# Applying four layer norms on VectorE with one tensor_scalar per graph, in a four-layer graph kernel on one core

## The chip, the core and the metric

The kernel runs on one NeuronCore of a Trainium2 chip. Times are device microseconds of one execution. Lower is better. The engines are TensorE (PE in the rows; its weight loads are PEld), VectorE (DVE), ScalarE (ACT), GpSimd (POOL) and SyncE (SP), which only issues transfers here.

## The reference

64 graphs of 128 nodes with 128 features each pass through four layers. Behind each, the input is added and a layer norm without gain is applied:

```python
def _layernorm(x, axis=-1, eps=1e-05):
    m = jnp.mean(x, axis=axis, keepdims=True)
    v = jnp.var(x, axis=axis, keepdims=True)
    return (x - m) / jnp.sqrt(v + eps)

x = _layernorm(x + _L0_gnn_ref(x, adj, ...))   # gated graph network, three rounds of a GRU cell
x = _layernorm(x + _L1_gnn_ref(x, adj, ...))   # attention, four heads, leaky ReLU, masked softmax
x = _layernorm(x + _L2_gnn_ref(x, adj, ...))   # attention by four edge types
x = _layernorm(x + _L3_gnn_ref(x, adj, ...))   # attention, one head
```

All is float32. The norms are numbered 0 to 3 below.

## The kernel before

The kernel has two parts. Part 1 computes the gated network for pairs of groups of four graphs and leaves `x + result` in SBUF, in `y_all`. Part 2 computes norm 0, the three attentions and norms 1 to 3. This case is about part 2, which starts at about 311 us of the span.

Part 2 works on groups of four graphs (`G = 4`), 16 groups in all. A group has one of four slots `Z`. Time is cut into **beats**: in each beat one new group enters at age 0, and the three before it are at ages 1, 2 and 3 (4 for what is left). So four groups at different stages are in flight. After a first and before a last stretch with only some of the ages, each engine runs a loop over sets of four beats.

What each engine does in a beat, and in which order, is written out by hand: `ACT_ORDER`, `DVE_ORDER`, `POOL_ORDER` and `PE_ORDER` list (age, step, number), and each engine's function `step` turns an entry into a wait and its instructions. An engine never runs a step before the ones listed ahead of it. So a step that is moved or grows holds up all that is listed behind it on its engine.

A layer norm goes through these steps:

- `statistics` (VectorE, L719): four `bn_stats`, one per graph, 128 nodes on the partitions and 128 features along them.
- `moments` (VectorE, L726): four `bn_aggr`, to mean and variance, in `mv`.
- `deviation` (GpSimd, L466 and L468): variance plus eps, then the power of -1/2, to `rstd`.
- `shift` (VectorE, L730): `nmr` = -mean x rstd, for four graphs in one small instruction.
- `normalise` (ScalarE, L562): one activation per graph, `x * rstd + nmr`, with scale and bias read per partition. Norm 0 has a small copy (L558) ahead.

Its result goes to `x13` (norms 0 and 2), `x2` (norm 1) or `x4` (norm 3, from where SyncE stores the group; `x4` is the third of the four score buffers of the slot). TensorE's step `transpose` (L894) waits for it in norms 0 to 2, and GpSimd's `bias` (L476) in norm 0.

Steps of the neighbourhood that the rows below show:

- `scores`, n = 0 to 3 for the heads of the first attention and 5 for the last (TensorE, L914 to L916): three matmuls into PSUM. `scores` 0 and 5 wait for `expand` (VectorE, L749, written to `s_own`); the others wait until VectorE has read the score before out of the same bank.
- `scale` (ScalarE, L593) copies a score times 0.2; `leaky` (VectorE, L769) takes the maximum of both; then `maxima` (VectorE, L773), `subtract` (GpSimd, L482), `exponential` (ScalarE, L596), `transpose_p` (TensorE, L837), `copy_p` (ScalarE, L599), and `mix` or `mix_heads` (TensorE, L938, L928).
- `inverse` (VectorE, L777) and `divide` (VectorE, L788) read what `mix` has left in PSUM.
- `scale_x` 1 to 3 (GpSimd, L472) multiply the transposed features for the edge types, 128x512 each; number 0 is ScalarE's.
- `masks` (VectorE, L736 and L737): five `tensor_scalar` from the integer edge types.

VectorE's order at the beat's end and at its beginning: leaky 3, shift 3, maxima 3, statistics 0, join 1, moments 0, masks 0, join 2, low_rows, shift 0, join 3, leaky 4, maxima 4, expand 1 (of the last attention), inverse 0. In the middle: inverse 1, divide 1, low_rows, shift 1, expand 0; and later inverse 2, shift 2, divide 2, leaky 1.

Of the kernel before, what the change touches and what calls it, by code (L numbers as in the profile page):

```python
# [31 lines left out]
ALU = mybir.AluOpType  # L32
ACT = mybir.ActivationFunctionType
AX = mybir.AxisListType

P = 128
G = 4
# [6 lines left out]
NZ = len(ZS)  # L44


def at(it, per, k):

    return it * per + k
# [24 lines left out]
]  # L74
ACT_ORDER = [
    (3, "copy_values", 1), (1, "copy_p", 2), (1, "exponential", 3), (3, "copy_s", 1), (1, "copy_p", 3),
    (3, "high_rows", 1), (4, "normalise", 3), (0, "normalise", 0), (2, "exponential", 4), (3, "scale", 5),
    (0, "copy_x", 0), (2, "copy_p", 4), (0, "copy_values", 0), (0, "copy_s", 0), (3, "exponential", 5),
    (0, "high_rows", 0), (3, "copy_p", 5), (1, "normalise", 1), (0, "scale", 0), (1, "copy_x", 1),
    (1, "scale_x", 0), (0, "scale", 1), (2, "normalise", 2), (0, "exponential", 0), (0, "scale", 2),  # L80
    (1, "copy_edge", 0), (0, "copy_p", 0), (0, "exponential", 1), (0, "scale", 3), (2, "copy_x", 2),
    (0, "copy_p", 1), (0, "exponential", 2),
]
DVE_ORDER = [
    (0, "statistics", 0), (2, "join", 1), (0, "moments", 0), (0, "masks", 0), (2, "join", 2),
    (3, "low_rows", 1), (0, "shift", 0), (2, "join", 3), (2, "leaky", 4), (2, "maxima", 4), (3, "expand", 1),
    (1, "inverse", 0), (1, "divide", 0), (3, "leaky", 5), (3, "maxima", 5), (1, "statistics", 1),
    (1, "moments", 1), (2, "inverse", 1), (2, "divide", 1), (0, "low_rows", 0), (1, "shift", 1),
    (0, "expand", 0), (2, "statistics", 2), (2, "moments", 2), (0, "leaky", 0), (0, "maxima", 0),
    (3, "inverse", 2), (2, "shift", 2), (3, "divide", 2), (0, "leaky", 1), (0, "maxima", 1),  # L90
    (3, "statistics", 3), (0, "leaky", 2), (3, "moments", 3), (0, "maxima", 2), (0, "leaky", 3),
    (3, "shift", 3), (0, "maxima", 3),
]
PE_ORDER = [
    (1, "transpose_p", 2), (2, "edge_scores", 2), (1, "transpose_p", 3), (3, "transpose_s", 1),
# [9 lines left out]
def program(nc, x, adj, ggnn_w, w_ih, w_hh, b_ih, b_hh, gat_w, gat_b, gat_a, edge_a, one_w, one_a, out):  # L105
# [16 lines left out]
    with ExitStack() as ctx:  # L122
        def sb(name, shape, dt=F32):
            return ctx.enter_context(nc.sbuf_tensor(name, shape, dt))
# [49 lines left out]
        minus_half = sb("minus_half", [P, G])  # L174
        tick = sb("tick", [P, 2 * NZ])
# [8 lines left out]
        mv = sb("mv", [P, NZ, 4, G, 2])  # L184
        ve = sb("ve", [P, NZ, 4, G])
        rstd = sb("rstd", [P, NZ, 4, G])
        nmr = sb("nmr", [P, NZ, 4, G])
        top = sb("top", [P, NZ, U, G])
        rden = sb("rden", [P, NZ, 3, H * G])
        adj_in = typ_in[:, 0:2, :]  # L190
# [41 lines left out]
        x13 = sb("x13", [P, NZ, W])  # L232
        x2 = sb("x2", [P, NZ, G, P + 1])
        x_t = sb("x_t", [P, NZ, W])
        y = sb("y", [P, NZ, W])
# [6 lines left out]
        x4 = score[:, :, 2, :]  # L242
# [50 lines left out]
        ln_dve = sems_z("ln_dve")  # L293
        ln_pool = sems_z("ln_pool")
        x_normed = sems_z("x_normed")
# [18 lines left out]
        out_stored = sems_z("out_stored")  # L314
# [4 lines left out]
        def cols(g):  # L319
            return slice(g * P, (g + 1) * P)  # L320
# [4 lines left out]
        def y2_graph(it, Z, g):  # L325
            return y_all[:, bass.ds(it * (NZ * W) + Z * W + g * P, P)]
# [111 lines left out]
        @block.gpsimd  # L438
        def _(pool):
            nc.gpsimd.memset(ident[:, :], 1.0).then_inc(const_pool, 1)  # L440
            pool.wait_ge(const_pool, 1)
            nc.gpsimd.affine_select(out=ident[:, :], in_=ident[:, :], compare_op=ALU.is_equal, fill=0.0,
                                    base=0, pattern=[[-1, P]], channel_multiplier=1).then_inc(const_pool, 1)
            nc.gpsimd.memset(eps[:, :], EPS)
            nc.gpsimd.memset(minus_half[:, :], -0.5).then_inc(const_pool, 1)


            def turn_step(name, X, l, it):
                if name == "keep":
                    pool.wait_ge(z_ready[X], at(it, L, l + 1))  # L450
                    if l == 0:
                        pool.wait_ge(xt_hi_ready[X], at(it, 1, 1))
                    else:
                        pool.wait_ge(h_new[X], at(it, L, l))
                    old = x_t1 if l == 0 else h_t
                    nc.gpsimd.tensor_tensor(zh[:, X, :], z_g[:, X, :], old[:, X, :], ALU.mult).then_inc(zh_ready[X], 1)  # L456

            part_1_turns(pool, POOL_TURN, turn_step)


            pool.wait_ge(edge_in, 16 * K)

            def step(name, n, Z, it):
                if name == "deviation":
                    pool.wait_ge(ln_dve[Z], at(it, 12, 3 * n + 2))
                    nc.gpsimd.tensor_tensor(ve[:, Z, n, :], mv[:, Z, n, :, 1], eps[:, :], ALU.add).then_inc(ln_pool[Z], 1)  # L466
                    pool.wait_ge(ln_pool[Z], at(it, 8, 2 * n + 1))
                    nc.gpsimd.tensor_tensor(rstd[:, Z, n, :], ve[:, Z, n, :], minus_half[:, :],  # L468
                                            ALU.pow).then_inc(ln_pool[Z], 1)
                elif name == "scale_x":  # L470
                    pool.wait_ge(xt_copied[Z], at(it, 4, 2))
                    nc.gpsimd.tensor_tensor(xs_t[:, Z, n, :], x_t[:, Z, :], edge_a_c[:, n:n + 1].to_broadcast([P, W]),  # L472
                                            ALU.mult).then_inc(xs_ready[Z], 1)
                elif name == "bias":
                    pool.wait_ge(x_normed[Z], at(it, 4, 1))
                    nc.gpsimd.tensor_tensor(g4(y[:, Z, :]), g4(x13[:, Z, :]),  # L476
                                            b_row[:, :].unsqueeze(1).to_broadcast([P, G, P]),
                                            ALU.add).then_inc(y_ready[Z], 1)
                elif name == "subtract":
                    s = g4(score[:, Z, n % H, :])  # L480
                    pool.wait_ge(top_ready[Z], at(it, 2 * U, 2 * n + 2))
                    nc.gpsimd.tensor_tensor(s, s, top[:, Z, n, :].unsqueeze(2).to_broadcast([P, G, P]),  # L482
                                            ALU.subtract).then_inc(sub_ready[Z], 1)
                elif name == "residual":
                    pool.wait_ge(y_ready[Z], at(it, 4, 1))
                    pool.wait_ge(divided[Z], at(it, 4, 2))
                    nc.gpsimd.tensor_tensor(y[:, Z, :], mixed[:, Z, :], y[:, Z, :], ALU.add).then_inc(y_ready[Z], 1)  # L487

            part_2_beats(pool, POOL_ORDER, step)


        @block.scalar
        def _(act):
# [57 lines left out]

            def step(name, n, Z, it):
                b0, b1 = zbank(Z)[:, 0, :], zbank(Z)[:, 1, :]
                if name == "normalise":
                    act.wait_ge(ln_dve[Z], at(it, 12, 3 * n + 3))
                    if n == 0:

                        nc.scalar.copy(tick[:, Z:Z + 1], minus_half[:, 0:1])  # L558
                    for g in range(G):
                        src = y2_graph(it, Z, g) if n == 0 else y[:, Z, cols(g)]  # L560
                        dst = (x13[:, Z, cols(g)], x2[:, Z, g, 0:P], x13[:, Z, cols(g)], x4[:, Z, cols(g)])[n]
                        last = nc.scalar.activation(dst, src, ACT.Identity, bias=nmr[:, Z, n, g:g + 1],  # L562
                                                    scale=rstd[:, Z, n, g:g + 1])
                    last.then_inc(x_normed[Z], 1)
                elif name == "copy_x":
                    act.wait_ge(xt_ready[Z], at(it, 3, n + 1))
                    nc.scalar.copy(x_t[:, Z, :], b0).then_inc(xt_copied[Z], 1)  # L567
                elif name == "copy_values":
# [4 lines left out]
                elif name == "copy_s":  # L573

                    for twice in range(2):
                        last = nc.scalar.copy(s_node[:, Z, twice * LOW:(twice + 1) * LOW].rearrange("p (b q s) -> p b q s", b=2, s=S),
                                              products(Z, n)[:, :, :, VW[n] - S:VW[n]])
                    last.then_inc(f_copied[Z], 1)
                elif name == "high_rows":
                    act.wait_ge(f_ready[Z], at(it, 4, 2 * n + 2))  # L580
                    nc.scalar.activation(s_rows[:, Z, :], b1[0:R, 0:P], ACT.Identity,
                                         bias=c_rows[:, n:n + 1]).then_inc(f_copied[Z], 1)
# [22 lines left out]
        def _(dve):  # L605
            V = nc.vector
# [30 lines left out]
            for h in range(H):  # L637
                head = slice(h * C, (h + 1) * C)
                V.tensor_copy(a_wide[head, h:h + 1], a_src[head, :])
                last = V.tensor_copy(a_wide[head, H + h:H + h + 1], a_dst[head, :])  # L640
# [71 lines left out]
            def step(name, n, Z, it):  # L712
# [7 lines left out]
                    last.then_inc(ln_dve[Z], 1)  # L720
                elif name == "moments":

                    dve.wait_ge(ln_dve[Z], at(it, 12, 3 * n + 1))
                    V.memset(tick[:, NZ + Z:NZ + Z + 1], 0.0)
                    for g in range(G):
                        last = V.bn_aggr(mv[:, Z, n, g, :], stats[:, Z, n, g, :])  # L726
                    last.then_inc(ln_dve[Z], 1)
                elif name == "shift":
                    dve.wait_ge(ln_pool[Z], at(it, 8, 2 * n + 2))
                    V.scalar_tensor_tensor(out=nmr[:, Z, n, :], in0=mv[:, Z, n, :, 0], scalar=-1.0, in1=rstd[:, Z, n, :],  # L730
                                           op0=ALU.mult, op1=ALU.mult).then_inc(ln_dve[Z], 1)
                elif name == "masks":

                    dve.wait_ge(typ_loaded[Z], at(it, 16, 16))
# [247 lines left out]
```

## Time and profile before

| what | value |
|---|---|
| median of 3 runs | 861.01 us (849.76 to 861.54) |
| profiled execution | 852.47 us, its span 850.7 us |
| mean granted TensorE clock | 0.85 of full speed |
| TensorE matmuls, busy | 737.9 us (87%) |
| VectorE, busy | 616.1 us (72%) |
| ScalarE, busy | 548.7 us (64%) |
| GpSimd, busy | 339.1 us (40%) |

The span is the time from the first to the last instruction in the profile. Busy shares are averages over two parts with different limits. The busy share of the transfers (26 GB/s over the span) is small. The granted clock is what the chip's throttle let TensorE have; it goes between two levels, 2.4 and 1.2 GHz.

### The profile page before, as it was taken

How to read it: one execution, taken by the hardware profiler on the slowest of the kernel's cores; microseconds unless marked ns; L12 is line 12 of the kernel's file. 1: busy time of each engine (PE TensorE's matmuls, PEld its weight loads, DVE VectorE, ACT ScalarE, POOL GpSimd, SP SyncE). 2: the span in 40 equal slices, each digit the busy share in tenths (PEclk: the TensorE clock that was granted, in tenths of full speed). 3: DMA queues.
4: the chain of work that ended last, by engine and by line, in shares of the span. 5: the costliest groups of instructions: out<-in, count | busy, mean ns of one | idle time of the engine just before them, and what ended most of it. 6: DMA issues, size and time to landing. Idle time of an engine off the chain costs nothing.

```text
span 850.7 us, 12566 instructions
## 1 busy us (share of the span) xinstructions
PE 737.9 (87%) x3937; PEld 577.3 (68%) x3977; DVE 616.1 (72%) x1669; ACT 548.7 (64%) x1115; POOL 339.1 (40%) x360
## 2 busy tenths in 40 slices
PE   5999999999999955798889889888988888898862
PEld 4777777777777733586677667667767766776751
DVE  4797888878888863256788767677876786776652
ACT  3676767767777644346677767676766686676532
POOL 0121212121222222245556646565665566555421
PEclk9999999999999985568799868898876997787765
DMA  4201202022020100000000002000002000000000
GB/s 108 75 26 50 74 0 74 1 73 74 0 74 17 32 13 0 13 13 1 12 13 14 1 13 64 4 10 13 12 0 62 13 12 1 12 13 0 13 13 25
DMA packets 45558, 22.11 MB, mean 26 GB/s; under 512 B 3153, under 2 KB 45521, under 8 KB 45521
## 3 DMA queue, kind: packets, MB, share of 16 engines
q1 hardware_dynamic: 44304, 21.70, 9.3%
q8 instruction: 13, 0.21, 0.1%
q10 hardware_dynamic: 1216, 0.00, 0.1%
q14 instruction: 25, 0.20, 0.1%
HBM read 17.51 MB, written 4.19 MB: 26 GB/s over the span
## 4 chain that ended last, share of the span: by engine, by line
PE 67%; DVE 16%; ACT 10%; issue 5%; POOL 1%; DMA 0%; SPq 0%; DVEq 0%; POOLq 0%; ACTq 0%
PE bank_a L831 5%; PE bank_b L831 5%; PE bank_a L833 4%; PE bank_b L833 4%; PE bank_a L832 4%; PE bank_b L832 4%; PE bank_a L837 4%; ACT x L562 3%; PE bank_b L837 3%; PE bank_b L899 3%; PE bank_a L928 3%; PE bank_a L915 2%; PE bank_b L938 2%; PE bank_b L915 2%; PE bank_a L938 2%
## 5 line engine op out<-in xcount | busy, mean ns | idle before, releaser
L482 POOL TENSOR_TENSOR score<-score,top 128x512 f32<-128x512 f32 x96 | 105.4, 1098 | 155.9 <-DVE top L773 155.6
L456 POOL TENSOR_TENSOR zh<-z_g,h_t 128x512 f32<-128x512 f32 x32 | 41.3, 1289 | 150.1 <-ACT z_g L539 150.1
L596 ACT ACTIVATE score<-score 128x512 f32<-128x512 f32 x96 | 61.0, 635 | 36.6 <-POOL score L482 36.5
L468 POOL TENSOR_TENSOR rstd<-ve,minus_half 128x4 f32<-128x4 f32 x64 | 68.6, 1072 | 5.0
L773 DVE TENSOR_REDUCE top<-score 128x4 f32<-128x512 f32 x96 | 65.3, 680 | 2.4
L562 ACT ACTIVATE x<-y,nmr,rstd 128x128 f32<-128x128 f32 x128 | 52.6, 483 | 11.2 <-DVE nmr L730 11.2
L456 POOL TENSOR_TENSOR zh<-z_g,x_t 128x512 f32<-128x512 f32 x16 | 20.7, 1293 | 95.8 <-ACT z_g L539 95.8
L769 DVE TENSOR_TENSOR score<-bank_a,score 128x512 f32<-128x512 f32 x40 | 27.6, 691 | 42.4 <-ACT score L593 42.4
L769 DVE TENSOR_TENSOR score<-bank_b,score 128x512 f32<-128x512 f32 x40 | 27.7, 692 | 40.6 <-ACT score L593 40.5
L527 ACT CAST h_hi<-h_t 128x512 fp32r<-128x512 f32 x32 | 19.8, 620 | 49.7 <-DVE h_t L695 49.7
L472 POOL TENSOR_TENSOR prob_t<-x_t,edge_a_c 128x512 f32<-128x512 f32 x48 | 49.2, 1039 | 0.7 <-ACT x_t L567 0.7
L466 POOL TENSOR_TENSOR ve<-mv,eps 128x4 f32<-128x4 f32 x64 | 15.1, 237 | 82.1 <-DVE mv L726 82.0
L719 DVE BATCH_NORM_STATS2 stats<-y 128x6 f32<-128x128 f32 x192 | 41.4, 276 | 3.0 <-POOL y L487 2.9
L837 PE MATMUL bank_a<-ident,score 128*128 128x128 f32 x192 | 37.7, 330 | 4.2 <-ACT score L596 3.9
L593 ACT ACTIVATE score<-bank_a 128x512 f32<-128x512 f32 x40 | 23.8, 594 | 26.4 <-PE bank_a L916 26.1
L837 PE MATMUL bank_b<-ident,score 128*128 128x128 f32 x192 | 35.0, 312 | 6.1 <-ACT score L596 5.7
L593 ACT ACTIVATE score<-bank_b 128x512 f32<-128x512 f32 x40 | 23.7, 593 | 25.8 <-PE bank_b L916 25.8
L954 PEld LDWEIGHTS bank_a<-prob_t,x_t 128*128 128x128 f32 x256 | 38.1, 213 | 1.8
L954 PE MATMUL bank_b<-prob_t,x_t 128*128 128x128 f32 x256 | 35.3, 283 | 4.2 <-DVE score L758 2.1
L599 ACT COPY prob_t<-bank_a 128x512 f32<-128x512 f32 x48 | 28.3, 590 | 16.0 <-PE bank_a L837 16.0
L954 PE MATMUL bank_a<-prob_t,x_t 128*128 128x128 f32 x256 | 37.2, 292 | 1.4 <-issue 1.0
L698 DVE TENSOR_TENSOR h_lo<-h_t,h_hi 128x512 fp32r<-128x512 f32 x32 | 22.2, 693 | 21.9 <-ACT h_hi L527 21.9
(225 smaller groups left out, 2360.3 us busy)
## 6 DMA issues: line engine op xcount, KB each, us to landing
x_in<-in_x SPq DMA_DIRECT2D x8, 512.0 KB, 3.9
typ_in<-in_adj SPq DMA_DIRECT2D x8, 512.0 KB, 5.2
y_all<-in_x SPq DMA_DIRECT2D x8, 512.0 KB, 6.2
typ_in<-in_adj SPq DMA_DIRECT2D x16, 256.0 KB, 3.3
out_x<-score SPq DMA_DIRECT2D x16, 256.0 KB, 2.3
w_raw<-in_L_gnn_w_ih SPq DMA_DIRECT2D x1, 192.0 KB, 2.8
w_raw<-in_L_gnn_weight SPq DMA_DIRECT2D x1, 192.0 KB, 3.2
w_raw<-in_L_gnn_w_hh SPq DMA_DIRECT2D x1, 192.0 KB, 3.3
```

Source lines behind the costliest of these rows:

```text
L456: nc.gpsimd.tensor_tensor(zh[:, X, :], z_g[:, X, :], old[:, X, :], ALU.mult).then_inc(zh_ready[X], 1)
L468: nc.gpsimd.tensor_tensor(rstd[:, Z, n, :], ve[:, Z, n, :], minus_half[:, :], ALU.pow).then_inc(ln_pool[Z], 1)
L482: nc.gpsimd.tensor_tensor(s, s, top[:, Z, n, :].unsqueeze(2).to_broadcast([P, G, P]), ALU.subtract).then_inc(sub_ready[Z], 1)
L562: last = nc.scalar.activation(dst, src, ACT.Identity, bias=nmr[:, Z, n, g:g + 1], scale=rstd[:, Z, n, g:g + 1])
L596: nc.scalar.activation(score[:, Z, n % H, :], score[:, Z, n % H, :], ACT.Exp).then_inc(p_ready[Z], 1)
L769: V.tensor_tensor(score[:, Z, n % H, :], b0, score[:, Z, n % H, :], ALU.max).then_inc(top_ready[Z], 1)
L773: V.tensor_reduce(top[:, Z, n, :], g4(score[:, Z, n % H, :]), AX.X, ALU.max).then_inc(top_ready[Z], 1)
L831: mm(dst, w_hi, m_hi, start=start, stop=False)
L832: mm(dst, w_lo, m_hi, start=False, stop=False)
L833: return mm(dst, w_hi, m_lo, start=False, stop=stop)
L837: last = tr(dst[:, cols(g)], src[:, cols(g)], ident[:, :])
L954: last = mm(b[:, cols(g)], x_t[:, Z, cols(g)], xs_t[:, Z, n, cols(g)], start=False, stop=(g == G - 1))
```

## The change

ScalarE's step `normalise` and VectorE's step `shift` are gone. VectorE has a step `normalise` in the places of `shift` in its order, also for norm 3, which ScalarE had applied one beat later (age 4). It runs one `tensor_scalar` per graph, subtract then multiply, with `mv` and `rstd` as the two scalars per partition. The tile `nmr` and the small copy ahead of norm 0 are gone, and the counts of `ln_dve` are two per norm in place of three. For norm 3 VectorE waits for the group's earlier store itself.

```diff
 ACT_ORDER = [
-    (3, "high_rows", 1), (4, "normalise", 3), (0, "normalise", 0), (2, "exponential", 4), (3, "scale", 5),
+    (3, "high_rows", 1), (2, "exponential", 4), (3, "scale", 5),
...
-    (0, "high_rows", 0), (3, "copy_p", 5), (1, "normalise", 1), (0, "scale", 0), (1, "copy_x", 1),
-    (1, "scale_x", 0), (0, "scale", 1), (2, "normalise", 2), (0, "exponential", 0), (0, "scale", 2),
+    (0, "high_rows", 0), (3, "copy_p", 5), (0, "scale", 0), (1, "copy_x", 1),
+    (1, "scale_x", 0), (0, "scale", 1), (0, "exponential", 0), (0, "scale", 2),
 DVE_ORDER = [
-    (3, "low_rows", 1), (0, "shift", 0), (2, "join", 3), (2, "leaky", 4), (2, "maxima", 4), (3, "expand", 1),
+    (3, "low_rows", 1), (0, "normalise", 0), (2, "join", 3), (2, "leaky", 4), (2, "maxima", 4), (3, "expand", 1),
...
-    (1, "moments", 1), (2, "inverse", 1), (2, "divide", 1), (0, "low_rows", 0), (1, "shift", 1),
+    (1, "moments", 1), (2, "inverse", 1), (2, "divide", 1), (0, "low_rows", 0), (1, "normalise", 1),
...
-    (3, "inverse", 2), (2, "shift", 2), (3, "divide", 2), (0, "leaky", 1), (0, "maxima", 1),
+    (3, "inverse", 2), (2, "normalise", 2), (3, "divide", 2), (0, "leaky", 1), (0, "maxima", 1),
...
-    (3, "shift", 3), (0, "maxima", 3),
+    (3, "normalise", 3), (0, "maxima", 3),
...
-                if name == "normalise":
-                    act.wait_ge(ln_dve[Z], at(it, 12, 3 * n + 3))
-                    if n == 0:
-
-                        nc.scalar.copy(tick[:, Z:Z + 1], minus_half[:, 0:1])
-                    for g in range(G):
-                        src = y2_graph(it, Z, g) if n == 0 else y[:, Z, cols(g)]
-                        dst = (x13[:, Z, cols(g)], x2[:, Z, g, 0:P], x13[:, Z, cols(g)], x4[:, Z, cols(g)])[n]
-                        last = nc.scalar.activation(dst, src, ACT.Identity, bias=nmr[:, Z, n, g:g + 1],
-                                                    scale=rstd[:, Z, n, g:g + 1])
-                    last.then_inc(x_normed[Z], 1)
...
-                elif name == "shift":
+                elif name == "normalise":
                     dve.wait_ge(ln_pool[Z], at(it, 8, 2 * n + 2))
-                    V.scalar_tensor_tensor(out=nmr[:, Z, n, :], in0=mv[:, Z, n, :, 0], scalar=-1.0, in1=rstd[:, Z, n, :],
-                                           op0=ALU.mult, op1=ALU.mult).then_inc(ln_dve[Z], 1)
+                    if n == 3:
+                        dve.wait_ge(out_stored[Z], at(it, 16, 16))
+                    for g in range(G):
+                        src = y2_graph(it, Z, g) if n == 0 else y[:, Z, cols(g)]
+                        dst = (x13[:, Z, cols(g)], x2[:, Z, g, 0:P], x13[:, Z, cols(g)], x4[:, Z, cols(g)])[n]
+                        last = V.tensor_scalar(dst, src, mv[:, Z, n, g, 0:1], rstd[:, Z, n, g:g + 1], ALU.subtract, ALU.mult)
+                    last.then_inc(x_normed[Z], 1)
```

## Rows read from the trace of the kernel before

**Rows 1.** The page, part 4: the chain that ended last, by engine.

```profile
PE 67%; DVE 16%; ACT 10%; issue 5%; POOL 1%; DMA 0%; SPq 0%; DVEq 0%; POOLq 0%; ACTq 0%
```

**Rows 2.** Busy time: length, then PE, PEld, DVE, ACT, POOL, PEclk, DMA share, GB/s.

```profile
373.00:756.30 383.30, 335.41 (x1947) 271.60 (x1979) 287.28 (x995) 265.06 (x599) 221.77 (x245) 0.83 0.05 15
...
576.77:606.27 29.50, 26.11 (x153) 21.01 (x154) 22.58 (x81) 20.49 (x48) 17.32 (x20) 0.83 0.03 9
606.27:636.85 30.58, 27.41 (x152) 21.98 (x154) 22.66 (x80) 20.77 (x48) 17.31 (x20) 0.78 0.03 9
```

**Rows 3.** Timeline (start, duration, what, idle before): ScalarE's normalisation 0; score 2.

```profile
609.87 1.66 ACT L562 ACTIVATE x<-y_all,nmr,rstd 128x128 f32 x4
...
599.57 0.39 PE L916 MATMUL bank_a<-sel_src,s_rows 64*128 64x512 f32 x1
...
600.09 0.58 ACT L593 ACTIVATE score<-bank_a 128x512 f32<-128x512 f32 x1
```

**Rows 4.** VectorE's tensor_scalar: duration in ns (least/median/most) by line, and four masks undisturbed.

```profile
L645 DVE TENSOR_SCALAR b_diag<-ident,gat_b_c x1: 279/279/279, 9.7 to 9.7; 128x128 f32<-128x128 f32 x1
L736 DVE TENSOR_SCALAR mask<-typ_in x64: 392/415/814, 314.2 to 757.7; 128x512 bf16<-128x512 int32 x64
...
314.17 1.40 DVE L736 TENSOR_SCALAR mask<-typ_in 128x512 bf16<-128x512 int32 x4
```

**Rows 5.** Timeline of VectorE and GpSimd where a tensor_scalar meets GpSimd's work.

```profile
158.50 1.29 POOL L456 TENSOR_TENSOR zh<-z_g,h_t 128x512 f32<-128x512 f32 x1 [4.80 <-ACT z_g L539]
159.29 0.79 DVE L665 TENSOR_SCALAR edges<-typ_in 128x512 fp32r<-128x512 int32 x1
...
576.25 1.04 POOL L472 TENSOR_TENSOR prob_t<-x_t,edge_a_c 128x512 f32<-128x512 f32 x1
576.77 1.81 DVE L736 TENSOR_SCALAR mask<-typ_in 128x512 bf16<-128x512 int32 x4
577.71 1.25 POOL L468 TENSOR_TENSOR rstd<-ve,minus_half 128x4 f32<-128x4 f32 x1
```

**Rows 6.** Timeline around shift 3, and the expansion before scores 5.

```profile
603.02 1.04 POOL L482 TENSOR_TENSOR score<-score,top 128x512 f32<-128x512 f32 x1
...
603.76 0.32 DVE L730 SCALAR_TENSOR_TENSOR nmr<-mv,rstd 128x4 f32<-128x4 f32 x1
604.00 0.67 DVE L773 TENSOR_REDUCE top<-score 128x4 f32<-128x512 f32 x1
...
611.68 0.67 DVE L749 TENSOR_TENSOR s_own<-s_rows,own 64x512 fp32r<-64x512 f32 x1
```

**Rows 7.** Timeline of TensorE: transpose of exponential 3, scores 5, scores 5 a beat earlier.

```profile
606.82 0.66 PE L837 MATMUL bank_a<-ident,score 128*128 128x128 f32 x4 [0.15 <-ACT score L596]
...
612.41 0.61 PE L914 MATMUL bank_b<-mask,big_ident 128*128 128x512 bf16 x1
...
583.23 0.50 PE L915 MATMUL bank_b<-s_own,sel_dst 64*128 64x512 f32 x1 [0.54 <-DVE s_own L749]
```

**Rows 8.** Timeline: shift 1 on VectorE, scores 0 on TensorE.

```profile
590.52 0.16 DVE L730 SCALAR_TENSOR_TENSOR nmr<-mv,rstd 128x4 f32<-128x4 f32 x1
...
591.42 0.58 PE L914 MATMUL bank_a<-mask,big_ident 128*128 128x512 bf16 x1 [1.70 <-DVE s_own L749]
```

**Rows 9.** Timeline around shift 2: VectorE, and GpSimd's two products.

```profile
596.06 0.32 DVE L730 SCALAR_TENSOR_TENSOR nmr<-mv,rstd 128x4 f32<-128x4 f32 x1
596.29 1.11 DVE L788 SCALAR_TENSOR_TENSOR y<-bank_b,rden,x 128x128 f32<-128x128 f32 x4
598.16 0.69 DVE L769 TENSOR_TENSOR score<-bank_a,score 128x512 f32<-128x512 f32 x1 [0.75 <-ACT score L593]
...
595.31 1.04 POOL L482 TENSOR_TENSOR score<-score,top 128x512 f32<-128x512 f32 x1 [1.46 <-DVE top L773]
596.31 2.04 POOL L472 TENSOR_TENSOR prob_t<-x_t,edge_a_c 128x512 f32<-128x512 f32 x2
```

**Rows 10.** The chain in order of time, near the end.

```profile
823.79 1.66 ACT x L562 x4
```

More of the change, by code:

```diff
@@ L186, in program @@
         rstd = sb("rstd", [P, NZ, 4, G])
-        nmr = sb("nmr", [P, NZ, 4, G])
         top = sb("top", [P, NZ, U, G])
@@ L464, in step @@
                 if name == "deviation":
-                    pool.wait_ge(ln_dve[Z], at(it, 12, 3 * n + 2))
+                    pool.wait_ge(ln_dve[Z], at(it, 8, 2 * n + 2))
                     nc.gpsimd.tensor_tensor(ve[:, Z, n, :], mv[:, Z, n, :, 1], eps[:, :], ALU.add).then_inc(ln_pool[Z], 1)
@@ L553, in step @@
                 b0, b1 = zbank(Z)[:, 0, :], zbank(Z)[:, 1, :]
-                if name == "normalise":
-                    act.wait_ge(ln_dve[Z], at(it, 12, 3 * n + 3))
-                    if n == 0:
-                        nc.scalar.copy(tick[:, Z:Z + 1], minus_half[:, 0:1])
-                    for g in range(G):
-                        src = y2_graph(it, Z, g) if n == 0 else y[:, Z, cols(g)]
-                        dst = (x13[:, Z, cols(g)], x2[:, Z, g, 0:P], x13[:, Z, cols(g)], x4[:, Z, cols(g)])[n]
-                        last = nc.scalar.activation(dst, src, ACT.Identity, bias=nmr[:, Z, n, g:g + 1],
-                                                    scale=rstd[:, Z, n, g:g + 1])
-                    last.then_inc(x_normed[Z], 1)
-                elif name == "copy_x":
+                if name == "copy_x":
                     act.wait_ge(xt_ready[Z], at(it, 3, n + 1))
@@ L721, in step @@
                 elif name == "moments":
-                    dve.wait_ge(ln_dve[Z], at(it, 12, 3 * n + 1))
+                    dve.wait_ge(ln_dve[Z], at(it, 8, 2 * n + 1))
                     V.memset(tick[:, NZ + Z:NZ + Z + 1], 0.0)
```

## Prediction

> **What bounds the kernel now.** I read the page first, then the chain of waits, then the timeline of single beats. The chain is TensorE for two thirds, with VectorE second at 16% and ScalarE third at 10% [rows 1]. The second part runs in beats, one group of four graphs entering per beat. Between 373.0 and 756.3 us lie 13 beats, 29.5 us each on average (383.3 / 13), in which VectorE is busy 22.1 us and ScalarE 20.4 us (287.28 / 13 and 265.06 / 13) [rows 2]. On average both have room. But each engine's order is written out by hand, so what counts is whether the moved instructions stand in front of something that TensorE waits for. The timeline has to tell that.
>
> **What leaves ScalarE.** Four normalisations per beat, each four instructions in 1.66 us [rows 3], and the small copy ahead of the first: 6.6 us of 20.4. What does this buy? One of the four stands in the chain: normalisation 2, then an exponential, then the scaled copy of score 2. TensorE finished that score at 599.57 + 0.39 = 599.96, and ScalarE started on it at 600.09 [rows 3]. So with ScalarE free, the copy starts 0.1 us earlier per beat. The other three lie in waits for TensorE and GpSimd, and give nothing in a steady beat.
>
> **What one instruction costs on VectorE.** Its form (128x128 float32, SBUF to SBUF, two scalars per partition) does not occur before. The nearest row is L645, the same shape with one such scalar, 279 ns. Instructions of this kind overlap: four masks took 1.40 us at a median of 0.415 each, so the distance is (1.40 - 0.415) / 3 = 0.33, or 0.08 less than the duration [rows 4]. I take 279 - 80 = 200 ns each, 0.80 us for four. The upper bound is the division at L788, also 128x128 with a scalar per partition but two tensor inputs: 1.11 us for four [rows 9]. I stay with 0.80, since L645 has the form but for one scalar. The Trainium skill (VectorE: DVE Perf Modes, The TRN2 errata) puts an SBUF to SBUF instruction at 58 + FD/Accel cycles, here an estimate of 127 ns, and 0.51 us for four; by it each of four terms below would be some 0.3 us smaller and the total 16 us lower. L645 is over twice that, and the row decides.
>
> **What else it costs: GpSimd.** A tensor_scalar on VectorE waits for a GpSimd instruction in flight. L665 started at 159.29 and took 0.79 us; the GpSimd multiply begun at 158.50 ended at 159.79, and L665 0.29 after it [rows 5]. The masks show it in this part: 1.81 us for four when a GpSimd product (576.25 to 577.29) is under way, against 1.40 without [rows 4, 5]. And GpSimd gets in between VectorE's instructions: its rstd, begun at 577.71, read its input and ended at 578.96, though the four masks ran on until 576.77 + 1.81 = 578.58, and a fifth behind them [rows 5]. The Trainium skill (SBUF — State Buffer, Who interferes with whom) says that VectorE in a two-port mode and GpSimd take a shared pair of ports for a whole instruction, and that the other one blocks; the trace agrees, by the 0.50 us that L665 stood until the multiply ended.
>
> **Normalisation 3, at the end of the beat.** The removed shift takes VectorE from 603.76 to 604.00, and the maximum (3) follows [rows 6]. The normalisation starts in its place, but GpSimd's subtraction runs until 603.02 + 1.04 = 604.06; then 0.80 us: the maximum is 604.86 - 604.00 = 0.86 us later (upper 1.17). Behind it wait subtraction 3, exponential 3 and TensorE's transpose at 606.82, which already waits 0.15 us for that exponential [rows 7]. No cover.
>
> **Normalisation 0.** Shift 0 (0.16 us, like the one in [rows 8]) becomes 0.80: +0.64 (upper 0.95). Behind it on VectorE stand join 3, the edge maximum and the expansion of the row sums, which ends at 611.68 + 0.67 = 612.35 [rows 6]; TensorE takes it at 612.41, and one beat before it waited 0.54 us for the same thing [rows 7]. So it is exposed too: these two make 1.50 us, with no more than 0.1 of cover.
>
> **Normalisation 1.** Shift 1 takes 0.16 us, or holds VectorE for 0.08 by the overlap above, and TensorE waits 1.70 us for that expansion before scores 0 [rows 8]. +0.72 (upper 1.03), wholly exposed. GpSimd has nothing in flight there.
>
> **Normalisation 2.** Here are both cover and collision. Before: shift 2 at 596.06, division 2 from 596.29 for 1.11, then 0.75 us idle until leaky 1 at 598.16 [rows 9]. GpSimd at that time: a subtraction until 596.35, then two products back to back, 596.31 for 2.04 us. If the four instructions keep GpSimd out, they run 596.35 to 597.15, the division to 598.2, and nothing is late. If the engines alternate, as rstd did among the masks, instruction 1 runs, then a product (1.0), instruction 2, a product (1.0), then the last two: about 0.1 + 1.0 + 0.1 + 1.0 + 0.3 = 2.5, to 598.9, the division to 600.0, and leaky 1 is 1.8 to 1.9 us late. If each instruction also costs its full 0.28 it is 2.3. Behind leaky 1 stands a ladder that nothing covers (TensorE's score, ScalarE's copy, VectorE's maximum, for scores 2 and 3). Bounds 0 to 2.3; I take 1.9, because a queued GpSimd instruction was let in between masks.
>
> **TensorE's clock.** TensorE is busy 335.4 of 383.3 us in the 13 beats [rows 2], so it idles 3.7 us a beat, and it would idle some 7.5. It is granted half speed (1.2 of 2.4 GHz) in stretches behind such waits: of two beats side by side, 29.50 and 30.58 us long, the mean clocks were 0.83 and 0.78 [rows 2]. More idling can mean more of the low level. The step between them is 1.1 us a beat; the lower bound is nothing. I take 0.5.
>
> **The sum.** Per full beat 1.50 + 0.72 + 1.9 + 0.5 - 0.1 = 4.5 us. I count 14 full beats (the 13 measured, and the first and last ones in which only some ages are present as one more): 63 us. Against it stand the four places at the two ends of this part where a normalisation is waited for by everything: there 1.66 us of ScalarE [rows 10] with the shift ahead of it (0.16, [rows 8]) becomes 0.80, about 1 us each, -4. In all +59 on the profiled execution's 852.5 us (span 850.7): 911.5, say 912. The runs' median is 861.0, two of three near it and one at 849.8; the profiled one is near the fast one, and the same spread may lie on the result, which the range takes in.
>
> **Rivals.**
> *A, VectorE keeps GpSimd out.* Normalisation 2 then hides in the 0.75 us of idle time, and the products wait, which they can. For it: the first mask went ahead of a queued GpSimd instruction. 4.5 - 1.9 = 2.6 a beat, 36 - 4 = +32: 885.
> *B, the clock feeds back.* The new waits cut into the stretches that run at 2.4 GHz now (beat 576.77 has 0.83), and the clock falls well below 0.78. Two steps like the one from 0.83 to 0.78 instead of half a one, about 2 us more a beat: 940. Against it: the ladder of scores is bound by latency, and a slow TensorE costs less there.
> *C, not slower.* VectorE has 29.5 - 22.1 = 7.4 us of idle time in a beat, ScalarE loses 6.6 of work, and if ScalarE's copies and exponentials came so much earlier that the expansions were no longer last in front of TensorE, the cost would vanish. It decides at the 0.54, 0.15 and 1.70 us waits of TensorE: they would have to shrink. Against it: the waits end on VectorE's expansion, and what stands ahead of it is VectorE's own work. Then only -0.1 x 14 - 4 is left: 847.
> *D, the change's instruction runs at one element per cycle.* Then four cost up to 1.11: +0.31 at four places, 1.2 a beat, 17 us more: 929. Inside the range.
>
> **How the numbers follow.** Forecast with D as its upper half: 0.45. A: 0.27. B: 0.16. C: 0.12, of which 0.03 below -2%. The range reaches from below A (875) to above B (945); outside are C and a small part of B, under 0.2. 2% is about what a measurement of this kernel can tell from no change. Slower by over 2%: 0.45 + 0.16 + most of A (0.24) = 0.85. Within 2%: 0.12. Faster: 0.03.
>
> **What would show it.** In the profile after: L730 and L562 gone, 256 new tensor_scalar instructions near 0.28 us each where nothing blocks them; those of normalisation 2 with a mean well above that, blocked around the two products (A: near 0.28, and the products longer); ScalarE's busy time down by about 105 us; TensorE's waits for the expansion near 1.2 and 2.4 us, its wait for exponential 3 near 1 us; a beat near 34 us; the mean clock of the beats below 0.83. The prediction is wrong if VectorE's idle time takes the new work without the waits of TensorE growing, or if the clock rises.

## Result and the profile after

| | before | after |
|---|---|---|
| median of 10 runs each | 856.03 us (849.76 to 863.72) | 936.52 us (934.4 to 940.58) |
| ratio, with its 95% interval | | 1.0957 (1.0906 to 1.1008) |
| span of the profiled execution | 850.7 us | 932.2 us |
| mean granted clock in it | 0.850 | 0.820 |

The change makes the kernel 9.6% slower. The median is 80 us up, where 56 were forecast (912 on the 856 of these runs); 936.5 lies inside the stated range.

The page after, part 1 and the first line of part 4. Against [rows 1], VectorE's share of the chain has gone from 16 to 25%, and ScalarE's from 10 to 5%.

```profile
PE 768.3 (82%) x3937; PEld 600.0 (64%) x3977; DVE 699.3 (75%) x1861; ACT 449.4 (48%) x843; POOL 339.7 (36%) x360
...
PE 63%; DVE 25%; issue 5%; ACT 5%; POOL 1%; DMA 0%; SPq 0%; DVEq 0%; POOLq 0%; ACTq 0%
```

The same 13 beats as in [rows 2], by stretch after (columns as there).

```profile
372.64:832.17 459.53, 365.46 (x1927) 293.44 (x1960) 356.81 (x1149) 185.98 (x382) 222.81 (x245) 0.77 0.04 13
```

A beat takes 459.5 / 13 = 35.35 us in place of 29.49: 5.86 more. That is 76 of the 81.5 us between the spans; the other 5 lie at the end of the second part. VectorE's busy time grew by 5.3 us a beat ((356.81 - 287.28) / 13), ScalarE's fell by 6.1. TensorE idles 7.2 us a beat ((459.5 - 365.5) / 13) in place of 3.7, and is busy 2.3 us longer with the same work, because the mean clock fell from 0.83 to 0.77.

The new instruction by its kinds of output, after (duration in ns: least/median/most).

```profile
L723 DVE TENSOR_SCALAR x<-y,mv,rstd x128: 316/344/1184, 356.8 to 907.3; 128x128 f32<-128x128 f32 x128
L723 DVE TENSOR_SCALAR x<-y_all,mv,rstd x64: 330/342/347, 317.6 to 837.4; 128x128 f32 x48, 128x128 f32<-128x128 f32 x16
L723 DVE TENSOR_SCALAR score<-y,mv,rstd x64: 333/340/1054, 438.2 to 929.1; 128x128 f32<-128x128 f32 x64
```

The median is 342 ns and not the 279 of L645 in [rows 4]; four take 1.12 us. And some take over a microsecond. Timeline of norm 2 after, in the beat that corresponds to [rows 9]:

```profile
677.40 1.04 POOL L481 TENSOR_TENSOR score<-score,top 128x512 f32<-128x512 f32 x1 [1.46 <-DVE top L766]
678.40 2.04 POOL L471 TENSOR_TENSOR prob_t<-x_t,edge_a_c 128x512 f32<-128x512 f32 x2
...
678.15 2.62 DVE L723 TENSOR_SCALAR x<-y,mv,rstd 128x128 f32<-128x128 f32 x4
680.70 1.11 DVE L781 SCALAR_TENSOR_TENSOR y<-bank_b,rden,x 128x128 f32<-128x128 f32 x4
681.74 0.68 DVE L762 TENSOR_TENSOR score<-bank_b,score 128x512 f32<-128x512 f32 x1
...
682.47 0.39 PE L907 MATMUL bank_b<-mask,big_ident 128*128 128x512 bf16 x1 [1.69 <-DVE score L762]
```

The four instructions take 2.62 us instead of 1.12, and they end one instruction after GpSimd's two products are done (680.44). The products themselves take their usual 2.04: GpSimd gives nothing up. Leaky 1 follows with no idle time behind the division, and TensorE waits 1.69 us for it. In five of the 13 beats the four take 2.6 us. In the other eight they take 3.3 to 3.4, as the subtraction ahead of the products is then in the way as well, so three of the four instructions wait:

```profile
640.00 3.29 DVE L723 TENSOR_SCALAR x<-y,mv,rstd 128x128 f32<-128x128 f32 x4
...
639.91 1.04 POOL L481 TENSOR_TENSOR score<-score,top 128x512 f32<-128x512 f32 x1 [0.77 <-DVE top L766]
640.91 2.04 POOL L471 TENSOR_TENSOR prob_t<-x_t,edge_a_c 128x512 f32<-128x512 f32 x2
```

The other three norms, timeline after (norm 0, norm 1 with the score behind it, norm 3):

```profile
659.01 1.12 DVE L723 TENSOR_SCALAR x<-y_all,mv,rstd 128x128 f32 x4
660.16 0.69 DVE L751 TENSOR_TENSOR score<-bank_a,score 128x512 f32<-128x512 f32 x1
...
671.66 1.12 DVE L723 TENSOR_SCALAR x<-y,mv,rstd 128x128 f32<-128x128 f32 x4
672.70 0.67 DVE L742 TENSOR_TENSOR s_own<-s_rows,own 64x512 fp32r<-64x512 f32 x1
...
674.03 0.79 PE L908 MATMUL bank_b<-s_own,sel_dst 64*128 64x512 f32 x1 [3.32 <-DVE s_own L742]
...
687.25 1.14 DVE L723 TENSOR_SCALAR score<-y,mv,rstd 128x128 f32<-128x128 f32 x4
688.32 0.67 DVE L766 TENSOR_REDUCE top<-score 128x4 f32<-128x512 f32 x1
```

Norm 0 holds VectorE for 1.15 us, norm 1 for 1.04, norm 3 for 1.07. Less the shifts (0.19, 0.08 and 0.24) that is 0.96, 0.96 and 0.83 a beat. Where TensorE pays is seen in its waits over the second part, before and then after:

```profile
PE bank_b L915 <- DVE s_own L749: 14.0, 8, 3.1
PE bank_a L915 <- DVE s_own L749: 12.4, 9, 2.5
PE bank_b L914 <- DVE s_own L749: 10.7, 5, 2.8
PE bank_a L914 <- DVE score L769: 7.7, 14, 1.4
PE bank_a L914 <- DVE s_own L749: 7.6, 6, 1.7
...
PE bank_b L914 <- DVE score L769: 4.0, 10, 0.5
```

```profile
PE bank_a L907 <- DVE score L762: 20.5, 11, 3.4
PE bank_a L908 <- DVE s_own L742: 20.2, 9, 3.3
PE bank_b L908 <- DVE s_own L742: 19.3, 8, 3.8
PE bank_b L907 <- DVE score L762: 17.9, 13, 3.4
PE bank_b L907 <- DVE s_own L742: 15.2, 8, 2.8
PE bank_a L907 <- DVE s_own L742: 9.2, 4, 2.7
```

(Columns: total us, times, longest.) The waits for the expansions rose from 44.7 to 63.9 us. Those for a leaky score rose from 11.7 to 38.4; in the 13 beats most of that is one wait a beat, 1.7 to 3.4 us, for leaky 1, behind norm 2.

**The clock in the times.** The kernel before spreads by 2.5% from run to run, from 842.24 to 863.58 us over its 32 runs in this study that have a clock, and the granted clock goes with it: 0.870 in the fastest, 0.840 in the slowest. A straight line through them, time = 1361.2 - 595.5 x clock, leaves a spread of 1.8 us. So I give for each kernel also its mean distance from that line, called "at equal clock". It is book-keeping: it parts what goes with the clock from what does not, and it doesn't say what set the clock. If an edit's own waits lower the clock, that part of its cost is not in the number at equal clock. For the changed kernel (0.82, outside the line's 0.835 to 0.870, so drawn out) it gives +63 at equal clock and +15 with the clock, of +79 in the mean. Three runs below (0.834, 0.832 and 0.827) lie outside as well. The stated ratios set the faster runs against each other, so with such a spread they can differ from what the medians say, while a line through the 19 faster ones of the 32 alone moves no number at equal clock by more than 1 us.

### The profile page after: what moved, and what is told of

It is laid out like the page before. It is cut to its first block, busy times and chain, and to the rows that moved or that the text cites. A ratio compares the mean times of both kernels' runs of the same rounds, so it can differ in the third digit from the quotient of the medians.

```text
span 932.2 us, 12451 instructions
## 1 busy us (share of the span) xinstructions
PE 768.3 (82%) x3937; PEld 600.0 (64%) x3977; DVE 699.3 (75%) x1861; ACT 449.4 (48%) x843; POOL 339.7 (36%) x360
## 4 chain that ended last, share of the span: by engine, by line
PE 63%; DVE 25%; issue 5%; ACT 5%; POOL 1%; DMA 0%; SPq 0%; DVEq 0%; POOLq 0%; ACTq 0%
DVE x L723 8%; PE bank_a L824 5%; PE bank_b L824 5%; PE bank_a L830 4%; PE bank_a L826 4%; PE bank_a L825 4%; PE bank_b L830 4%; PE bank_b L826 4%; PE bank_b L825 3%; DVE y L781 3%; PE bank_b L892 3%; DVE score L762 2%; PE bank_a L908 2%; PE bank_a L892 2%; PE bank_b L931 2%
## 5 line engine op out<-in xcount | busy, mean ns | idle before, releaser
L723 DVE TENSOR_SCALAR x<-y,mv,rstd 128x128 f32<-128x128 f32 x128 | 63.3, 557 | 0.5
L830 PE MATMUL bank_a<-ident,score 128*128 128x128 f32 x192 | 42.1, 359 | 7.2 <-ACT score L584 6.6
L830 PE MATMUL bank_b<-ident,score 128*128 128x128 f32 x192 | 39.1, 339 | 8.2 <-ACT score L584 7.7
L908 PE MATMUL bank_a<-s_own,sel_dst 64*128 64x512 f32 x40 | 27.5, 687 | 20.2 <-DVE s_own L742 20.2
L907 PE MATMUL bank_b<-mask,big_ident 128*128 128x512 bf16 x32 | 16.2, 505 | 33.1 <-DVE score L762 17.9
L908 PE MATMUL bank_b<-s_own,sel_dst 64*128 64x512 f32 x40 | 26.4, 660 | 19.3 <-DVE s_own L742 19.3
L830 PEld LDWEIGHTS bank_a<-ident,score 128*128 128x128 f32 x192 | 30.2, 185 | 17.3 <-ACT score L584 16.3
L947 PEld LDWEIGHTS bank_a<-prob_t,x_t 128*128 128x128 f32 x256 | 40.1, 223 | 1.9
```

The source lines that it names most:

```text
L723: last = V.tensor_scalar(dst, src, mv[:, Z, n, g, 0:1], rstd[:, Z, n, g:g + 1], ALU.subtract, ALU.mult)
L830: last = tr(dst[:, cols(g)], src[:, cols(g)], ident[:, :])
L908: mm(b0, sel_dst[:, h, :], s_own[:, Z, :], start=False, stop=False)
```

## Experiments

Each was timed beside the kernel before.

| run | median us | ratio (95%) | mean clock | at equal clock |
|---|---|---|---|---|
| norm 0 alone | 870.79 | 1.0293 (1.0172 to 1.0413) | 0.854 | +17 |
| norm 1 alone | 867.73 | 1.0266 (1.0192 to 1.0340) | 0.853 | +14 |
| norm 2 alone | 896.86 | 1.0623 (1.0554 to 1.0692) | 0.834 | +31 |
| norm 3 alone | 853.08 | 1.0116 (1.0042 to 1.0191) | 0.868 | +9 |
| products on ScalarE | 902.48 | 1.0473 (1.0423 to 1.0523) | 0.844 | +43 |
| norm 2 alone, products on ScalarE | 875.48 | 1.0195 (1.0131 to 1.0260) | 0.827 | +7 |
| one scalar | 918.50 | 1.0682 (1.0636 to 1.0728) | 0.832 | +53 |
| ScalarE, one instruction a norm | 845.05 | 0.9798 (0.9738 to 0.9858) | 0.865 | -2 |
| short fills | 851.62 | 0.9892 (0.9849 to 0.9934) | 0.864 | +4 |
| long fills | 879.33 | 1.0246 (1.0195 to 1.0296) | 0.858 | +29 |
| norms 0, 1 behind the expansions | 851.06 | 0.9928 (0.9886 to 0.9969) | 0.866 | +5 |
| all four behind | 894.82 | 1.0422 (1.0369 to 1.0475) | 0.851 | +39 |

### One norm at a time

The edit, for norm 1; the others alike, each in its own shift's place, with ScalarE's entry taken out and the counts of `ln_dve` adapted:

```diff
-    ... (0, "low_rows", 0), (1, "shift", 1),
+    ... (0, "low_rows", 0), (1, "normalise", 1),
```

> Only norm 0 is applied by VectorE, in the place of its shift. Norm 3, which stays with ScalarE, gets a count of its own (x4_normed) for the store. Theory (VectorE's work stands ahead of the expansion that TensorE waits for): 1.15 less the shift's 0.19 is 0.96 us a beat, 13 us, less 1 at the start; 12 to 17 us with the clock. Rival (ScalarE's relief pays for it): within 4 us of before.

> Only norm 1 is applied by VectorE, in the place of its shift. Theory: 1.04 less 0.08 is 0.96 us a beat ahead of the expansion for scores 0, 13 us, 12 to 17 with the clock. If the four single norms add up to less than the 80 us of all four, the rest is the clock's or an interplay of them; if they add up to it, each beat just gets longer by what stands in VectorE's queue.

> Only norm 2 is applied by VectorE (in the place of its shift), norms 0, 1 and 3 stay with ScalarE. Theory of the ports: here GpSimd's two products stand between the four instructions, which take 2.6 to 3.4 us instead of 1.12; less the shift's 0.23 and VectorE's idle 0.75 that is 1.6 to 2.4 us a beat, over 14 beats some 28 us, with the clock up to 35. Rival (no collision, the idle time hides it): under 5 us more than before.

> Only norm 3 is applied by VectorE, in the place of its shift, ahead of maximum 3. Theory: 1.07 less the shift's 0.24 is 0.83 us a beat, 12 us, 10 to 15 with the clock. Rival (the transpose of head 3 is not waited for by anything late): within 4 us of before.

At equal clock +17, +14, +31 and +9: in the order expected, norms 0 and 1 at the upper end or inside, norm 3 a little under. They add up to 71, against 63 for all four together. So the whole is no more than its parts, and needs no interplay of the four to explain it. In the raw times they add to 56 of 80 (medians 12.8, 9.7 and 38.8 above, and 4.9 below, the 858.0 of the kernel before beside them), because three of them are granted at least as good a clock as the kernel before. Norm 3 alone is not told apart by its median; its ratio says +1.2% (1.0042 to 1.0191), and at equal clock it is +9. Norm 2 alone, timeline in one beat:

```profile
554.00 2.63 DVE L743 TENSOR_SCALAR x<-y,mv,rstd 128x128 f32<-128x128 f32 x4
```

### GpSimd's products taken away

```diff
 POOL_ORDER:
-    (1, "scale_x", 1), (1, "scale_x", 2), (0, "subtract", 1), ...
+    (0, "subtract", 1), ...
 ACT_ORDER:
-    (1, "scale_x", 0), (0, "scale", 1), ...
+    (1, "scale_x", 0), (1, "scale_x", 1), (1, "scale_x", 2), (0, "scale", 1), ...
```

> The changed kernel, but GpSimd's products 1 and 2 are computed by ScalarE behind its product 0 (GpSimd keeps product 3). Theory of the ports: normalisation 2 falls from 2.6-3.4 us to 1.12 plus what is left of subtraction 0, 1.5 to 2.0 us a beat less, the kernel 22 to 30 us faster than the changed one (905 to 915). Rival (the collision is not what costs, only the length of the queue): no more than 5 us faster.

> Only norm 2 is applied by VectorE, and ScalarE computes products 1 and 2, so nothing of GpSimd but the end of a subtraction is in the way. Theory of the ports: the four instructions take 1.12 to 1.8 us, less 0.23 and the 0.75 idle, 0.1 to 0.8 us a beat, 1 to 11 us over before at an equal clock, against 35 for norm 2 alone with GpSimd's products in place. Rival (the length of the queue costs, not the ports): 30 us and more.

With all four norms on VectorE the products' move gives 34 us back (936.5 to 902.5), a little more than expected; 63 - 43 = 20 of them at equal clock. With norm 2 alone, +31 at equal clock falls to +7. The mean duration of its instructions, norm 2 alone first without and then with the products on ScalarE:

```profile
L743 DVE TENSOR_SCALAR x<-y,mv,rstd 128x128 f32<-128x128 f32 x64 | 42.0, 715 | 0.0
```

```profile
L745 DVE TENSOR_SCALAR x<-y,mv,rstd 128x128 f32<-128x128 f32 x64 | 20.2, 376 | 0.0
```

VectorE executes the same 64 instructions at the same place in its order. What changed is GpSimd's work beside them (and ScalarE's, which has room). A rival is that the move helps because GpSimd's own queue is shorter and subtraction 1 starts earlier. The trace speaks against it: in the changed kernel, with the products in place, GpSimd sits idle for 2.77 us before subtraction 1, waiting for VectorE's maximum, and with norm 2 alone it does the same:

```profile
683.21 1.04 POOL L481 TENSOR_TENSOR score<-score,top 128x512 f32<-128x512 f32 x1 [2.77 <-DVE top L766]
```

So it is the collision that makes norm 2 dear: 24 of its 31 us at equal clock, 21 in the medians. The Trainium skill (SBUF — State Buffer, Who interferes with whom) has the rule of an exclusive lock on a pair of ports, between VectorE in its two-port modes and GpSimd, that the first to start holds for its whole instruction. The trace agrees: the longest of the blocked instructions, 1.05 and 1.18 us in the lines of L723, stand beside 1.04 for a product.

### One scalar per partition

```diff
-    V.tensor_scalar(dst, src, mv[:, Z, n, g, 0:1], rstd[:, Z, n, g:g + 1], ALU.subtract, ALU.mult)
+    V.tensor_scalar(dst, src, mv[:, Z, n, g, 0:1], 0.5, ALU.subtract, ALU.mult)
```

> The changed kernel with the constant 0.5 in place of the inverse deviation, so the norms do not scale: one scalar per partition is read in place of two. If the second scalar is what makes the instruction 342 ns and not 279, it falls to 279, four take 0.86 in place of 1.12, and with three of four norms exposed by it the kernel is 0.26 x 3 x 14 = 11 us faster than the changed one (15 with the clock). Rival (the form runs one element per cycle either way): the duration stays 342 and the time stays.

```profile
L727 DVE TENSOR_SCALAR x<-y_all,mv x64: 274/282/288, 317.5 to 823.5; 128x128 f32 x48, 128x128 f32<-128x128 f32 x16
```

282 ns: with one scalar the instruction has the price of L645, and the second scalar costs 60 ns. The rival (one element per cycle in either form) falls. Whether the second scalar takes the 60 ns by itself or by a slower rate, this run doesn't tell. The time went down by 18 us, 10 of them at equal clock, as expected of 11.

### ScalarE relieved, VectorE left alone

```diff
-    for g in range(G):
-        ... nc.scalar.activation(dst, src, ACT.Identity, bias=nmr[:, Z, n, g:g + 1], scale=rstd[:, Z, n, g:g + 1])
+    ... nc.scalar.activation(all four, all four, ACT.Identity, bias=nmr[:, Z, n, 0:1], scale=rstd[:, Z, n, 0:1])
```

> The kernel before, but ScalarE applies each norm in one instruction over all four graphs with the first graph's scale and bias, so three of four graphs are normalised by wrong numbers: 0.6 us in place of 1.65, 4.2 us a beat less on ScalarE. Theory (ScalarE is not what the beat waits for): 3 to 8 us faster than before, most of it at the two ends. Rival C of the prediction (ScalarE bounds the beat): a good part of 4.2 us a beat, 30 us or more.

The instruction took 0.81 us and not 0.6, so ScalarE was relieved of (1.65 - 0.81) x 4 = 3.4 us a beat. TensorE's waits for VectorE's expansions and scores stayed the same to 0.3 us in each row; the longest ones:

```profile
PE bank_b L914 <- DVE s_own L748: 14.1, 8, 3.1
PE bank_a L914 <- DVE s_own L748: 12.7, 9, 2.5
```

At equal clock -2 us. The median is 15 us under that of before, and that goes with a mean clock of 0.865, so neither number is in the 3 to 8 us that were expected. ScalarE's relief takes none of these waits off TensorE, so there was little to gain from it directly. That the clock came out higher was not expected, and how it does is open.

### VectorE held, nothing else

```diff
     V.scalar_tensor_tensor(out=nmr[:, Z, n, :], ...).then_inc(ln_dve[Z], 1)
+    V.memset(idle[:, :], 0)      # first run;  1 in the second
```

> The kernel before, ScalarE's normalisations included, with one fill of 696 one-byte elements of a scratch tile behind each shift on VectorE, some 0.75 us with no read of SBUF: four times VectorE's time without the ports and without ScalarE's relief. Theory: 0.75 exposed three times and next to nothing at norm 2, 2.2 to 2.4 us a beat, 31 to 40 us slower than before with the clock. If only the collision on the ports cost time, it would be within 5 us of before.

> As the run with the fills before it, but the tile is filled with ones, so that the fill is not written in words of four bytes (it was, and took 0.2 us): now near 0.74 us of VectorE behind each shift of the kernel before, without a read of SBUF and with ScalarE's normalisations kept. Theory of the queue: exposed three times a beat, covered at norm 2 (0.75 us idle), 2.2 us a beat, +31 us at an equal granted clock. Theory that only the ports cost: nothing. Theory that the granted clock alone makes the time: it moves only as far as the clock does.

```profile
L733 DVE MEMSET idle<- 128x174 uint32 x64 | 13.0, 203 | 0.0
```

```profile
L733 DVE MEMSET idle<- 128x696 uint8 x64 | 40.8, 638 | 6.1
```

The first run did not do what it was made for: a fill of zeros was turned into 174 words and took 0.2 us. It tells only that this much is within the spread: +4 at equal clock, and a median 8 us under that of before. With ones it took 0.64 us, and the kernel lost 29 us at equal clock (18 in the median), where 31 was expected of a slightly longer fill. There is no read of SBUF in it, no fill took longer than 0.638 us, and ScalarE's work is unchanged. So VectorE's queue by itself, at these four places, costs about this much.

### The same norms, behind what TensorE waits for

```diff
-    (3, "low_rows", 1), (0, "shift", 0), ... (3, "expand", 1),
+    (3, "low_rows", 1), ... (3, "expand", 1), (0, "normalise", 0),
-    (1, "shift", 1), (0, "expand", 0),
+    (0, "expand", 0), (1, "normalise", 1),
-    (3, "shift", 3), (0, "maxima", 3),
+    (0, "maxima", 3), (3, "shift", 3),         # "normalise" in the run with all four
```

> VectorE applies norms 0 and 1, but behind the expansions that TensorE waits for, and shift 3 goes behind maximum 3; ScalarE keeps norms 2 and 3. Norm 3 has a count of its own. Theory of the queue: the same 2.2 us of VectorE a beat cost nothing there, and the shifts leave the path (0.08 + 0.19 + up to 0.15 a beat): 3 to 8 us faster than before at an equal clock, against +13 and +15 for the same norms ahead of the expansions. Rival (the amount of VectorE's work counts, wherever it stands): as far above before as norm 0 and norm 1 alone together, 25 us.

> All four norms on VectorE, as in the changed kernel, with products 1 and 2 on ScalarE, norms 0 and 1 behind the expansions and norm 3 behind maximum 3. What stays exposed: norm 3 ahead of the next beat's expansion (0.8 us) and a part of norm 2 (0.1 to 0.8), less the shifts: 0.6 to 1.4 us a beat, 8 to 20 us slower than before at an equal clock, and 55 to 70 faster than the changed kernel.

Norms 0 and 1 cost 17 + 14 = 31 us at equal clock ahead of the expansions and 5 behind them (with shift 3 behind maximum 3 too). This kernel comes out 0.7% under the kernel before (0.9928, interval 0.9886 to 0.9969), and so does the one with short fills (0.9892), which only adds work: so much can come with the clock alone. At equal clock it is not ahead: its advantage goes with the clock of 0.866, and in place of the 3 to 8 us by which it was to beat before it is 5 behind. One reason is seen in its timeline, the first row for norm 0 and the second for norm 1:

```profile
613.03 1.82 DVE L746 TENSOR_SCALAR x<-y_all,mv,rstd 128x128 f32 x4
...
623.08 1.10 DVE L746 TENSOR_SCALAR x<-y,mv,rstd 128x128 f32<-128x128 f32 x4
```

In its new place norm 0 meets GpSimd's subtraction 4, takes 1.82 us, and TensorE's transposes wait for it. The run with all four, which has products 1 and 2 on ScalarE too, missed by more: +39 where 8 to 20 were expected. Against the run with the products moved alone (+43), the new places give back only 4 us at equal clock and 8 in the medians. Timeline of it, norm 0 and norm 3 with GpSimd's instructions beside them:

```profile
604.22 1.83 DVE L729 TENSOR_SCALAR x<-y_all,mv,rstd 128x128 f32 x4
...
625.97 2.57 DVE L729 TENSOR_SCALAR score<-y,mv,rstd 128x128 f32<-128x128 f32 x4
...
603.78 1.41 POOL L486 TENSOR_TENSOR score<-score,top 128x512 f32<-128x512 f32 x1 [3.19 <-DVE top L772]
...
626.14 1.07 POOL L486 TENSOR_TENSOR score<-score,top 128x512 f32<-128x512 f32 x1 [0.59 <-DVE top L772]
627.17 1.04 POOL L476 TENSOR_TENSOR prob_t<-x_t,edge_a_c 128x512 f32<-128x512 f32 x1
```

Behind a maximum, VectorE's normalisation starts just when GpSimd starts the subtraction that this maximum released. So norm 3 runs into two GpSimd instructions (2.57 us), where ahead of the maximum it had met only the tail of one (1.14). An estimate from the runs at equal clock, if the costs add: 39 less 5 (norms 0 and 1 behind) and 7 (norm 2 with the products moved) leaves 27 us for norm 3 in its new place, against 9 in the old one. I had priced these places by what TensorE waits for alone, and left out the collision that norm 2 had already shown.

## Why the prediction was right, and where it was off

The direction and the range held. The mechanisms did in the main, with two terms too small and one of the wrong sign; all three errors lie on the same side, and the result is in the upper part of the range.

- **VectorE's order, norms 3, 0 and 1 (0.86, 0.64, 0.72).** Right in kind: single norms cost +9, +17 and +14 at equal clock, fills alone +29, and the same norms 0 and 1 behind the expansions +5. Measured in the beat they are 0.83, 0.96 and 0.96. The waits of TensorE named as signs came out otherwise in size. Those for the expansions, forecast near 1.2 and 2.4 us, were mostly 0.6 to 2.0 and 2.5 to 3.3. The one for exponential 3, forecast near 1 us, was 0.15 to 0.68, so norm 3 was in part covered there:

```profile
690.83 0.66 PE L830 MATMUL bank_b<-ident,score 128*128 128x128 f32 x4 [0.68 <-ACT score L584]
```

- **The price of an instruction (0.20 us apart, 0.80 for four).** Mis-sized. It is 0.26 apart and 1.12 for four. The step that failed was "I stay with 0.80, since L645 has the form but for one scalar": that one scalar is 60 ns. The upper bound of 1.11 was the right value, and D's 929 was nearer than the forecast. D's reason, one element per cycle, is not shown and not ruled out: `one_scalar` tests the form with one scalar only. What speaks against it is that the new instruction waits for GpSimd as the masks do, while the division at L788, from which D took its price, never took longer than 0.353 us in the kernel before, even beside the products of [rows 9]:

```profile
L788 DVE SCALAR_TENSOR_TENSOR y<-bank_a,rden,x x64: 334/342/353, 384.2 to 804.9; 128x128 f32<-128x128 f32 x64
```

- **Norm 2 and GpSimd (1.9, bounds 0 to 2.3).** Right, and a little small. The four take 2.62 to 3.43 us, which less 0.23 and the idle 0.75 is 1.6 to 2.45, in the mean of the 13 beats 2.1. The eight beats in which the subtraction ahead of the products is in the way too are at or just over the upper bound. The sign read from the masks held: GpSimd's queued instruction goes in between, one per instruction of VectorE. Rival A is refuted by the products' move.
- **The clock (0.5 a beat).** Too small. The four terms as measured, with the forecast's 0.1 for ScalarE, make 0.96 + 0.96 + 0.83 + 2.1 - 0.1 = 4.75 of 5.86 us, which leaves 1.1 a beat; the line gives 15 us in all, also about 1.1 a beat. Rival B's direction, and half its size.
- **The ends (-4).** Wrong. Outside the 13 beats the span grew by 5.3 us. The stretch behind them went from 94.4 to 100.0 us: those beats still have norms 1 to 3, with the collision (the four took 2.13 and 1.82 us there), and I had counted them as one beat in all.
- **ScalarE's relief (-0.1 a beat).** Right in the waits: -2 us at equal clock for 3.4 us a beat less work. That its clock came with it, 15 us in the median, was in no term. Rival C is refuted: TensorE's waits for the expansions grew.

In numbers: 14 x 4.5 - 4 = 59 was forecast; 13 x 5.86 + 5.3 = 81.5 it was. Of the 1.36 a beat between 5.86 and 4.5, the dearer instruction makes 0.32 at norm 0 and 0.24 at norm 1, the clock 0.6 and norm 2 0.2; the other 5 us are the ends.

## What to carry to other kernels

In a hand-ordered pipeline, work moved to another engine is priced by what stands behind it there, not by that engine's idle share: the same two norms cost 31 us at equal clock ahead of what TensorE waits for and 5 behind it. Before moving elementwise work to VectorE, lay GpSimd's timeline beside the new place: here each small `tensor_scalar` from SBUF to SBUF could wait out one GpSimd instruction, and up to three of four did. A place behind what TensorE waits for is no gain if it meets GpSimd's work, as norm 3 showed. And where the granted clock moves the time by more than the effect in question, compare at equal clock as well.

## What was not expected of the hardware

- The second scalar per partition costs 60 ns on top of an instruction of 282 ns (`one_scalar` against the changed kernel's 342).
- When VectorE has several short instructions and GpSimd several long ones, they take turns one by one: a blocked instruction of 0.34 us takes up to 1.05 to 1.18, while the products keep their 1.04.
- The time of one and the same kernel follows the granted clock along a line with 1.8 us of spread, from 842 us at 0.870 to 864 at 0.840. Small edits that take hardly anything off TensorE's waits (`act_wide`, the short fills) ran at a clock 0.02 above that of the kernel before beside them, and were 8 to 15 us faster in the median. Why is open.
- A fill with zeros over one-byte elements was executed in words of four bytes, in a third of the time (0.20 us against 0.64 for ones).
